# Cross-attention of a decoder layer: another order of the blocks' pieces on all engines

**Profile.** One profiled execution on the slowest core, in us unless ns is written; L12 is line 12 of the kernel. 1 busy time (PEld: TensorE's weight loads), 2 busy tenths in 40 slices (PEclk: granted clock), 3 DMA queues, 4 the chain that ended last, 5 costly groups with the idle time before them and its releaser, 6 DMA issues. The chain is left out here.

```text
span 3493.9 us, 63847 instructions
## 1 busy us (share of the span) xinstructions
PE 3160.6 (90%) x23976; PEld 1627.6 (47%) x23976; DVE 2756.2 (79%) x4703; ACT 2099.0 (60%) x4192; POOL 960.8 (27%) x1622
## 2 busy tenths in 40 slices
PE   7599999678499879999999999999968699999699
PEld 4244444444288533333333333333347454544546
DVE  7788886447677798999999999999557677776466
ACT  3178888245333226999999999999937233334130
POOL 4234433124333430111111111111132334445000
PEclk9699999878699977999999999999989899999789
DMA  4422220000000240010010010000003401000001
GB/s 167 137 53 65 65 59 21 28 1 1 25 1 1 94 140 20 21 29 20 21 30 20 20 29 21 20 26 24 2 20 121 149 26 51 26 26 1 17 1 48
DMA packets 69412, 143.97 MB, mean 41 GB/s; under 512 B 20752, under 2 KB 33872, under 8 KB 68976
## 3 DMA queue, kind: packets, MB, share of 16 engines
q1 hardware_dynamic: 64752, 135.70, 13.0%
q10 hardware_dynamic: 4352, 4.20, 0.4%
HBM read 83.07 MB, written 54.53 MB: 39 GB/s over the span
## 5 line engine op out<-in xcount | busy, mean ns | idle before, releaser
L612 ACT ACTIVATE L_parts<-L_attn_psS 128x512 f32<-128x512 f32 (+3 forms) x2816 | 1409.5, 573 | 146.5 <-PE L_attn_psS L739 104.2
L695 DVE TENSOR_REDUCE L_attn_tops<-L_attn_psM 128x2 f32<-128x1024 f32 x1152 | 1325.9, 1214 | 60.5 <-PE L_attn_psM L789 57.5
L789 PE MATMUL L_attn_psM<-L_K,L_Q 30*128 30x512 f32 (+4 forms) x2816 | 866.5, 492 | 63.7 <-PEq L199 27.2
L739 PE MATMUL L_attn_psS<-L_Q,L_K 32*128 32x512 f32 (+4 forms) x2816 | 876.3, 474 | 2.2 <-ACT L_parts L612 0.9
L760 PE MATMUL L_attn_psS<-L_parts,L_attn_V 128*32 128x256 f32 (+1 forms) x10752 | 855.6, 390 | 5.4 <-ACT L_parts L612 0.6
L739 PEld LDWEIGHTS L_attn_psS<-L_Q,L_K 32*128 32x128 f32 (+1 forms) x2816 | 408.4, 185 | 556.4 <-ACT L_parts L612 270.1
L789 PEld LDWEIGHTS L_attn_psM<-L_K,L_Q 30*128 30x128 f32 (+1 forms) x2816 | 389.2, 190 | 110.4 <-DVE L_attn_tops L695 58.7
L760 PEld LDWEIGHTS L_attn_psS<-L_parts,L_attn_V 128*32 128x32 f32 x10752 | 214.6, 108 | 354.6 <-issue 186.8
L689 DVE CUSTOM_DVE_ANT_0 L_attn_psM<-L_attn_psM,L_attn_wide 128x384 f32<-128x384 f32 (+3 forms) x512 | 236.5, 522 | 19.0 <-PE L_attn_psM L789 18.5
L2276 ACT ACTIVATE x_E<-x_psS 128x512 f32<-128x512 f32 x256 | 138.9, 595 | 184.3 <-PE x_psS L2399 170.7
L2322 DVE TENSOR_REDUCE x_tops<-x_psM 128x2 f32<-128x1024 f32 x128 | 153.2, 1206 | 92.5 <-PE x_psM L2428 92.4
(11 more groups left out here) (363 smaller groups left out, 4131.7 us busy)
## 6 DMA issues: line engine op xcount, KB each, us to landing
parts_q<-L_parts SPq DMA_DIRECT2D x64, 256.0 KB
parts_k<-L_parts SPq DMA_DIRECT2D x64, 256.0 KB
L_Q<-parts_q SPq DMA_DIRECT2D x192, 64.0 KB
L_K<-parts_k SPq DMA_DIRECT2D x192, 64.0 KB
L_Q<-parts_q SPq DMA_DIRECT2D x64, 128.0 KB
L_K<-parts_k SPq DMA_DIRECT2D x64, 128.0 KB
queries<-x1p_qo SPq DMA_DIRECT2D x16, 512.0 KB, 3.5
keys<-x1p_ko SPq DMA_DIRECT2D x16, 512.0 KB, 4.4
```

Source lines behind the costliest of these rows:

```text
L612: act.activation(E[(4 * n + s) % (4 * RING)][:, c0:], psS[bank][:, c0:], ACT.Exp, scale=scale).then_inc(e_done, 1)
L695: dve.tensor_reduce(dst, src, AX, ALU.max).then_inc(m_read, 1)
L739: pe.matmul(psS[bank][:, c0:], K[g.slot][r:r + RH, c, kt * P:(kt + 1) * P], Q[g.slot][r:r + RH, c, q * HALF + c0:(q + 1) * HALF], start=Tr ...
L789: last = pe.matmul(psM[bank][:, j * HALF:j * HALF + n], Q[t.slot][r:r + TOP, c, qt * P:(qt + 1) * P], K[t.slot][r:r + TOP, c, h * HALF:h * ...
```

**Old kernel.**

| | us |
|---|---|
| time, median of 3 (lowest to highest) | 3486.63 (3478.0 to 3487.77) |
| profiled execution | 3496.01 |
| its span | 3493.9 |
| PE busy | 3160.6 (90%) |
| DVE busy | 2756.2 (79%) |
| ACT busy | 2099.0 (60%) |
| POOL busy | 960.8 (27%) |

**Reference program.**

```python
Qp = query @ Wq + bq
K = _l2norm(key @ Wk + bk)
V = value @ Wv + bv
Q = _l2norm(Qp)
Q = Q.reshape(B, Nq, NUM_HEADS, HEAD_DIM).transpose(0, 2, 1, 3)
...
scores = jnp.einsum('bhqd,bhkd->bhqk', Q, K) * SCALE
attn = jax.nn.softmax(scores, axis=-1)
out = jnp.einsum('bhqk,bhkd->bhqd', attn, V)
out = out.transpose(0, 2, 1, 3).reshape(B, Nq, EMBED_DIM)
out = out @ Wo + bo
x = out + Qp
mu = jnp.mean(x, axis=-1, keepdims=True)
var = jnp.mean((x - mu) ** 2, axis=-1, keepdims=True)
return (x - mu) / jnp.sqrt(var + LN_EPS) * ln_gamma + ln_beta
# and around it
x = _layernorm(x + _L0_xattn_ref(x, ctx_768, ctx_768, ...), axis=-1)
```

**Patch.** TensorE, ScalarE, GpSimd and VectorE get another order within a turn, and there is a sixth place `f` behind `o`, with one turn more in all. On TensorE the transposes of the unit queries (`turn_q`) and the second half of the values (`values(.., 1)`) go from the end of a turn to the head of the next, and the query product and the output product are cut into halves with a pair of scores between them. ScalarE copies the turned queries at the head of the next turn, and does `normal` last. GpSimd does `residual` a turn later and first. VectorE takes the inner sums and the outer norm a turn later, at the head, and the first division ahead of `length`. No instruction's operands or sizes change.

```diff
--- before.py
+++ after.py
@@ -1117,7 +1117,7 @@
     wq, wo, weights = keep["x0_wq"], keep["x0_wo"], keep["x0_weights"]
     NB = NT // BLK
     HP = H // 2
-    TURNS = NB + 4
+    TURNS = NB + 5
     PER = NB // B
     with ExitStack() as ctx:
         m = Mem(nc, ctx)
@@ -1158,7 +1158,7 @@
         def turns(turn):
 
             for t in range(TURNS):
-                turn(*(t - j if 0 <= t - j < NB else None for j in range(5)))
+                turn(*(t - j if 0 <= t - j < NB else None for j in range(6)))
 
         tile = lambda u, k: u * BLK + k
 
@@ -1179,16 +1179,15 @@
                                                     X[:, tile(t, 2 * h + k), c * P:(c + 1) * P], ident[:])
                         last.then_inc(x_turned, 1)
 
-                def queries(t):
-                    for h in range(2):
-                        pe.wait_ge(xT_in, 2 * t + h + 1)
-                        if t >= 1:
-                            pe.wait_ge(qT_in, 2 * (t - 1) + h + 1)
-                        for k in range(2):
-                            for c in range(DC):
-                                last = pe.matmul(psQ[h][:, k * D:(k + 1) * D], xT[t % 2][:, c, (2 * h + k) * P:(2 * h + k + 1) * P],
-                                                 wq[:, c, :], start=(c == 0), stop=(c == DC - 1))
-                        last.then_inc(q_made, 1)
+                def queries(t, h):
+                    pe.wait_ge(xT_in, 2 * t + h + 1)
+                    if t >= 1:
+                        pe.wait_ge(qT_in, 2 * (t - 1) + h + 1)
+                    for k in range(2):
+                        for c in range(DC):
+                            last = pe.matmul(psQ[h][:, k * D:(k + 1) * D], xT[t % 2][:, c, (2 * h + k) * P:(2 * h + k + 1) * P],
+                                             wq[:, c, :], start=(c == 0), stop=(c == DC - 1))
+                    last.then_inc(q_made, 1)
 
                 def turn_q(t):
                     for h in range(2):
@@ -1220,37 +1219,41 @@
                                              E[:, 4 * c + j, :], start=True, stop=True)
                         last.then_inc(o_made, 1)
 
-                def product(v):
+                def product(v, h):
                     pe.wait_ge(divided, 4 * v + 4)
-                    for h in range(2):
-                        if v >= 1:
-                            pe.wait_ge(y_in, 2 * (v - 1) + h + 1)
-                        pe.wait_ge(xT_in, min(2 * (v + 2) + h + 1, 2 * NB))
-                        for k in range(2):
-                            for c in range(DC):
-                                last = pe.matmul(psT[h][:, k * D:(k + 1) * D], aT[v % 2][:, c, (2 * h + k) * P:(2 * h + k + 1) * P],
-                                                 wo[:, c, :], start=(c == 0), stop=(c == DC - 1))
-                        last.then_inc(c_made, 1)
+                    if v >= 1:
+                        pe.wait_ge(y_in, 2 * (v - 1) + h + 1)
+                    pe.wait_ge(xT_in, min(2 * (v + 2) + h + 1, 2 * NB))
+                    for k in range(2):
+                        for c in range(DC):
+                            last = pe.matmul(psT[h][:, k * D:(k + 1) * D], aT[v % 2][:, c, (2 * h + k) * P:(2 * h + k + 1) * P],
+                                             wo[:, c, :], start=(c == 0), stop=(c == DC - 1))
+                    last.then_inc(c_made, 1)
 
                 def turn(t, u, v, *_):
+                    if u is not None:
+                        turn_q(u)
                     if t is not None:
                         turn_x(t)
+                    if v is not None:
+                        values(v, 1)
                     if u is not None:
                         scores(u, 0)
                     if t is not None:
-                        queries(t)
+                        queries(t, 0)
                     if u is not None:
                         scores(u, 1)
+                    if t is not None:
+                        queries(t, 1)
+                    if u is not None:
                         values(u, 0)
+                        scores(u, 2)
                     if v is not None:
-                        product(v)
+                        product(v, 0)
                     if u is not None:
-                        scores(u, 2)
                         scores(u, 3)
-                    if t is not None:
-                        turn_q(t)
-                    if u is not None:
-                        values(u, 1)
+                    if v is not None:
+                        product(v, 1)
 
                 turns(turn)
 
@@ -1301,7 +1304,9 @@
                                               scale=rs[0][x % 2][:, k:k + 1])
                     last.then_inc(z_in, 1)
 
-                def turn(t, u, v, x, o):
+                def turn(t, u, v, x, o, _):
+                    if u is not None:
+                        copy(psQ, qT, q_turned, qT_in, u)
                     if t is not None:
                         copy(psT, xT, x_turned, xT_in, t)
                     if u is not None:
@@ -1314,13 +1319,11 @@
                         deviation(0, x, inner_sum, inner_root, inner_mul)
                     if o is not None:
                         deviation(1, o, outer_sum, outer_root, outer_norm)
-                    if x is not None:
-                        normal(x)
                     if u is not None:
                         exps(u, 2)
                         exps(u, 3)
-                    if t is not None:
-                        copy(psQ, qT, q_turned, qT_in, t)
+                    if x is not None:
+                        normal(x)
 
                 turns(turn)
 
@@ -1356,12 +1359,12 @@
                         pool.wait_ge(outer_norm, 2 * (x - 1))
                     pool.tensor_tensor(w[s][:], zb[s][:], X[:, tile(x, 0):tile(x + 1, 0), :], ALU.add).then_inc(z_pool, 1)
 
-                def turn(t, u, v, x, o):
+                def turn(t, u, v, x, o, _):
+                    if o is not None:
+                        residual(o)
                     if t is not None:
                         biased(t)
                         unit(t)
-                    if x is not None:
-                        residual(x)
 
                 turns(turn)
 
@@ -1439,7 +1442,12 @@
                                                  ALU.subtract, ALU.mult)
                     last.then_inc(outer_norm, 1)
 
-                def turn(t, u, v, x, o):
+                def turn(t, u, v, x, o, f):
+                    if x is not None:
+                        dve.wait_ge(y_in, 2 * x + 2)
+                        sums(0, x, y, inner_sum, inner_root)
+                    if f is not None:
+                        outer(f)
                     if v is not None:
                         divide(v, 1)
                     if t is not None:
@@ -1447,18 +1455,14 @@
                     if o is not None:
                         dve.wait_ge(z_pool, 3 * o + 3)
                         sums(1, o, w, outer_sum, outer_root)
+                    if u is not None:
+                        divide(u, 0)
                     if t is not None:
                         length(t)
                     if x is not None:
                         inner_scale(x)
-                    if u is not None:
-                        divide(u, 0)
                     if v is not None:
                         add(v)
-                        dve.wait_ge(y_in, 2 * v + 2)
-                        sums(0, v, y, inner_sum, inner_root)
-                    if o is not None:
-                        outer(o)
 
                 turns(turn)
 
```

**After the run.** The edit hardly moved the run time (-0.38%).

| | before | after |
|---|---|---|
| time, median of 20 runs (lowest to highest), us | 3490.95 (3478.0 to 3499.04) | 3478.8 (3468.78 to 3491.86) |
| ratio of the times, with its 95% interval | | 0.9962 (0.995 to 0.9973) |
| profiled execution, us | 3496.01 | 3473.46 |
| its span, us | 3493.9 | 3471.4 |

The kernel became 0.38% faster, with an interval of 0.27 to 0.5%; that is about 13 us, where 21 had been forecast.

The account below looks back on a forecast made before the run. The prediction took waits to hold the 23.8 us turn, with VectorE's 20.2 us as floor and 20.8 expected. About seven turns at 3.0 us, nothing at fill and drain: 3486.6 - 21 = 3465 us, range 3453 to 3480.

Parts of the forecast that it names:

- held by waits, not by work: Changed stage: no engine fills a turn of about 23.8 us; TensorE holds 19.8 us of work, VectorE 20.2, the rest latency.
- the score pairs between the halves: TensorE: score pairs between product halves give ScalarE's exponentials TensorE work to hide under; no separate size given.
- the query transposes and second values at the head of the next turn: TensorE: moving them lets the query norm's chain run beside values, scores and output product; no separate size given.
- the first division ahead of the length of the queries: VectorE: the division takes up the wait for the root of the queries' length, 18.6 us in five waits.
- 3.0 us in each of seven turns: Changed stage: each of about seven full turns falls from about 23.8 to 20.8 us, 21 us in all.
- a floor of 20.2 us a turn: VectorE: its busy time per turn, read from 825 to 865 us, is the best a turn can reach.
- 0.6 us for its meetings with TensorE: VectorE must meet TensorE once or twice a turn, so 20.8 us was expected instead of 20.2.
- nothing at fill and drain: Pipeline's start and end: the added turn of depth holds only the outer normalisation; no gain or loss was counted.
- the tail behind the last output product keeps its length: End of the stage: each step after the last product still waits for the one before, so no change.
- the forecast of 21 us: Whole kernel: total gain from about seven full turns at 3.0 us each, from 3486.6 to 3465 us.
- The rival told of: First division and last exponentials delay next transposes and scores: turns 25.5 us, 3 us extra fill, 3502 us; slower had 0.06.

**Why the prediction was right in direction and range, and which terms of its sum were mis-sized.**

**The outcome.** The kernel became 0.38% faster (3490.95 to 3478.8 us; 0.27 to 0.5%), about 13 us. The main cause is that the last four of a block's eight exponentials hold up TensorE less: the four early turns of the pipeline, which have no outer norm yet, fell from 24.4 to 19.0 us on average (97.70 to 76.06 us). Two moves do it. The score pairs go between the halves of TensorE's products, which brings the third pair ahead of the output product, and ScalarE scales the inner norm after these exponentials instead of before. With these two alone, everything else as before, the ratio was 0.9961 (0.9944 to 0.9977), the same as for the whole change with 0.9962. With the first alone it was 0.9988 (0.9973 to 1.0003), with the second alone 1.0004 (0.9988 to 1.0021). In the trace, the first alone brought the two turns without an inner norm to 19.1 and 18.6 us, but left the next two at 24.6 and 23.9; with both moves those took 18.8 and 19.0.

**Right: the turn was held by waits, not by work.** The prediction read 3.6 us per turn of 23.8 in which even VectorE stood idle, and TensorE waiting for exponentials. It also named one of the two moves that gained, the score pairs between the halves. It did not name the other, the scaling of the inner norm behind the last exponentials.

**Credited, but without a gain.** The prediction also credited the query transposes and second values at the head of the next turn, and the first division ahead of the length of the queries. Without any of these it was 0.9961, as just said. With VectorE's and GpSimd's orders alone put back, it was 0.9962 again. Most pieces that move from the end of a turn to the head of the next keep their neighbours in the engine's endless order, so for them it is the same schedule under another name: the query transposes, GpSimd's residual, the inner sums and the outer norm. The second values do change places, with the X transposes of the next turn, and gained nothing measurable either. The 18.6 us that VectorE had stood at the root of the queries' length were no loss, for other engines held the turn.

**Wrong term: 3.0 us in each of seven turns.** It was 5.4 us in each of the four early turns, and nothing in the two full ones, in which every place of the pipeline is filled (47.64 before, 47.84 us after). The prediction took a floor of 20.2 us a turn from VectorE's busy time in the kernel before and added 0.6 us for its meetings with TensorE. That floor was none. In the early turns VectorE has less to do: of the last one's 18.83 us it was busy 15.40 and TensorE 17.85, so TensorE's work limits them. For the full turns, the 40 us that the floor was read from are not a whole number of turns; over the two whole ones VectorE was busy 18.6 us each in the kernel before. And busy time is not work: the outer norm's four instructions took 3.24 and 2.90 us in these, where they need 1.38. With the outer norm moved behind the second division, the second full turn took 18.92 us with VectorE busy 16.74. That VectorE was busy 20.4 us a turn after the change, close to the 20.2, is chance, for it comes from a longer outer norm.

The full turns were held by a ring of waits: `add` (the residual sum) and the inner sums, outer norm, second division (of the second half of the heads) and the bias of the queries on VectorE, squares, roots and the third exponential pair on ScalarE, the fourth score pair and the second half of the output product on TensorE, and `add` again. VectorE idled 3.5 us a turn in it. What lengthens a piece of that ring lengthens the turn. The outer norm was such a piece: its four instructions took 5.75, 3.99 and 4.94 us in its first three blocks. One alone takes 0.40 us, and up to 2.51 us when one of GpSimd's (2.35 us each) is running. With the outer norm moved behind the second division, it took 2.24 and 1.38 us, and the two full turns 40.20 us for 47.84. With the residual on GpSimd cut from three instructions to one and the outer norm in its place, the longest instruction was 0.66 us and the two turns took 41.01 us. The Trainium skill, "SBUF — State Buffer", section "Who interferes with whom", counts `tensor_scalar` among the VectorE operations that can take the port pair shared with GpSimd, and says that the one that comes first has it for its whole instruction. The instruction lengths of this trace agree: 2.51 us is 0.40 and most of 2.35. No run here shows that a port is what they share.

That the two overlap so long comes with the gain itself. GpSimd's 7.2 us of residual start when ScalarE's scaling of the inner norm ends, which is now the end of its turn, just ahead of VectorE's outer norm. In the kernel before they already overlapped, by less: 3.24, 2.90 and 3.24 us. With only the scaling moved, or only the score pairs, each of the first five outer norms took 1.38 or 1.39 us; with both, the first three took 5.56, 5.52 and 3.43 us.

**Wrong term: nothing at fill and drain.** The fill was right (12.83 and 12.73 us). The drain grew by 8 us, from 76.21 to 84.19. The prediction had argued that the tail behind the last output product keeps its length, and it does: 28.0 us before and 27.7 after. It put the rest of the drain at nothing without a reason, and there the time was lost. VectorE works through its list in order: at 895.09 us it spent 5.50 us on another block's outer norm while the last block's row sums lay ready, and TensorE stood 10.80 us before its last output product. In the kernel before, the outer norm in that place had taken 1.38 us and was done before those row sums were. Two outer norms of 4.94 and 5.66 us stood ahead of earlier second divisions of the drain in the same way, and TensorE waited 6.49 us behind the second. With the outer norm moved behind the division the drain took 74.12 us.

**What it cost in all.** With that one move the kernel took 3455.05 us, 0.9916 (0.9903 to 0.993) of the time before. So by these ratios the change as made kept less than half of what its order of TensorE and ScalarE could give. Against the forecast of 21 us, the four early turns gave 21.6 us instead of 12, the two full ones nothing instead of 6, and the drain, with the seventh turn in it, took 8 us where 3 had been put as a gain. That the time came within the range, 1.2 us below its upper end of 3480, is in part luck: these misses cancel for the most part. The rival told of, a turn of 25.5 us held by the last exponentials, did not come: the two full turns took 24.6 and 23.2 us, and the outer norm was what held them above 20.

**What to carry to other kernels.**

In a software pipeline, look at the order of each engine as a ring: moving a piece over the edge of a turn changes nothing as long as it keeps its neighbours, moving it past one may. When one engine waits for another, check both ends of the wait, since here the work lay behind a product on TensorE and behind a scaling on ScalarE, and in turns that had both, freeing one end alone left them at 24 us. Busy time is no floor where instructions are stretched by another engine. After shifting work on GpSimd in time, see what VectorE does at that moment, put VectorE's SBUF-to-SBUF instructions where GpSimd rests, and keep them off the way to what TensorE waits for.

**What the runs showed of the hardware that had not been expected.**

A VectorE `tensor_scalar` from SBUF to SBUF (128x256, float32) of 0.40 us takes up to 2.51 us beside GpSimd's instructions of 2.35 us, so nearly the whole of the other instruction is waited out, and the four together lost up to 4.4 us: 5.75 us for 1.38. The batch norm statistics of the same size kept to 0.40 to 0.43 us throughout, beside GpSimd's instructions too.

About half of the 5.4 us that an early turn had lost came from TensorE's clock, not from the wait itself. In the kernel before TensorE idled 2.75 us for exponentials in such a turn, and the work behind that wait was slow; its timeline, and the windows of a stretch ahead of the wait and of this one (the granted clock is the third number from the end):

```profile
782.51 2.46 PE L1210 MATMUL x_psS<-x_qT,x_KB 32*128 32x512 f32 x4 [2.75 <-ACT x_E L1272]
784.91 1.97 PE L1198 MATMUL x_psQ<-ident,x_qn 128*128 128x128 f32 x8
786.81 1.88 PE L1219 MATMUL x_psZ<-x_E,L0x_OB 128*32 128x512 f32 x8
```

```profile
772.00:779.00 7.00, 5.87 (x34) 3.67 (x36) 2.10 (x5) 5.29 (x15) 3.78 (x3) 1.00 0.00 0
782.51:789.47 6.96, 6.96 (x28) 2.98 (x28) 3.52 (x11) 2.63 (x5) 5.08 (x3) 0.57 0.00 0
```

The same three groups in an early turn of the changed kernel, at a granted clock of 1.00:

```profile
777.32 1.52 PE L1209 MATMUL x_psS<-x_qT,x_KB 32*128 32x512 f32 x4 [0.80 <-ACT x_E L1275]
...
780.60 1.04 PE L1197 MATMUL x_psQ<-ident,x_qn 128*128 128x128 f32 x8
...
782.44 1.07 PE L1218 MATMUL x_psZ<-x_E,L0x_OB 128*32 128x512 f32 x8
```

A granted clock of 1.00 is the level of 2.4 GHz; 0.57 means mostly the level of 1.2 GHz. The difference is 0.94 + 0.93 + 0.81 = 2.7 us, for a wait of 2.75. So the wait cost about twice its length. The whole turns say the same: over the four early ones TensorE's busy time fell by 2.9 us a turn (82.68 to 71.15 us in all), and its idle time by 2.5 us (15.02 to 4.91).
